# Probabilities divided ahead of the transposes, and values as the stationary operand

## The diff under test

The first turn computes as it did; its instructions stand in another order. In the other seven turns VectorE sums the exponentials of a tile over the keys and takes the reciprocals; GpSimd multiplies the tile by them in place, and TensorE then transposes finished probabilities. The values are the stationary side (128 x 32: two heads), the transposed probabilities the moving side (64 columns), so the product comes out with the head's features on the partitions, as the output projection wants it. VectorE's division of the results and the two transposes of them are gone in these turns. The columns of ones stand behind the 32 value columns of a pair and are read in the first turn only. The lists of all engines are in another order in every turn. The diff is cut to its core; the other turns and engines are reordered in the same manner.

```diff
--- before.py
+++ after.py
@@ -32,6 +32,7 @@
 ROWS = P // 4
 NR = P // ROWS
 NM = ROWS // HD
+PW = 2 * HD
 VW = HD + 1
 DFF = 1024
 NJ = DFF // P
@@ -325,7 +326,7 @@
             pool.wait_ge(zero_ok, 2)
             for a in ("self", "cross"):
                 for odd in range(2):
-                    pool.memset(w[a + "_v"][odd * S:(odd + 1) * S, :, :, odd * VW + HD:odd * VW + VW], 1.0).then_inc(zero_ok, 1)
+                    pool.memset(w[a + "_v"][odd * S:(odd + 1) * S, :, :, PW + odd:PW + odd + 1], 1.0).then_inc(zero_ok, 1)
             pool.wait_ge(zero_ok, N_ZERO)
...
-        inv_sum, c_tok = sb("inv_sum", NH), w["c_tok"]
+        inv_sum, first_inv, c_tok = sb("inv_sum", 2, NH), sb("first_inv", NH), w["c_tok"]
...
-        pT_ps, pT_ok, v_sum_ps, inv_ok, tok_ok, c_ps, c_ok = (sem(n) for n in ("pT_ps", "pT_ok", "v_sum_ps", "inv_ok", "tok_ok", "c_ps", "c_ok"))
+        inv_ok, prob_ok, first_tok_ok = (sem(n) for n in ("inv_ok", "prob_ok", "first_tok_ok"))
+        pT_ps, pT_ok, c_ps, c_ok = (sem(n) for n in ("pT_ps", "pT_ok", "c_ps", "c_ok"))
...
-            sp.wait_ge(v_sum_ps, tile(TURNS - 1, NP))
+            sp.wait_ge(c_ps, TILES + tile(TURNS - 1, NP))
...
+            def scale(n, k):
+                t = sc[:, k % 2, :, :, :].rearrange("q f i k -> q (f i) k")
+                pool.wait_ge(inv_ok, 2 * tile(n - 1, k) + 2)
+                pool.tensor_tensor(t, t, inv_sum[:, k % 2, :].unsqueeze(2).broadcast_to([P, NH, S]), ALU.mult).then_inc(prob_ok, 1)
+
...
             def turn(n, prev, nxt, entry_of=None):
 
+                last_inv_std(n, 0, prev)
+                add_bias(prev, 6)
+                next_scale(n, 0, nxt)
                 next_add_mask(n, 0, nxt)
-                add_bias(prev, 6)
-
-                last_inv_std(n, 0, prev)
+                add_bias(prev, 7)
 
                 last_inv_std(n, 1, prev)
-                next_add_mask(n, 1, nxt)
-                add_bias(prev, 7)
-
-                last_inv_std(n, 2, prev)
-                next_add_mask(n, 2, nxt)
-                inv_std_in(nxt if entry_of is None else entry_of)
                 add_bias(n, 0)
                 add_bias_in(nxt, 0)
+                next_add_mask(n, 1, nxt)
+                next_scale(n, 1, nxt)
+
+                last_inv_std(n, 2, prev)
+                add_bias(n, 1)
+                add_bias_in(nxt, 1)
+                next_add_mask(n, 2, nxt)
+                next_scale(n, 2, nxt)
+
+                last_inv_std(n, 3, prev)
+                inv_std_in(nxt if entry_of is None else entry_of)
+                add_bias(n, 2)
+                next_scale(n, 3, nxt)
+                next_add_mask(n, 3, nxt)
+
...
@@ -1056,10 +1083,13 @@
                                            kB[a][f, c, 2 * p + b, :, :].rearrange("f m k -> f (m k)"), start=True, stop=True)
                 mm.then_inc(sc_ps, 1)
 
-            def probs_T(n, k, nxt):
+            def probs_T(n, k, nxt, first=False):
                 if k + 1 < TILES or nxt is not None:
                     pe.wait_ge(mul_ok, tile(n, k) + 2)
-                pe.wait_ge(exp_ok, tile(n, k) + 1)
+                if first:
+                    pe.wait_ge(exp_ok, tile(n, k) + 1)
+                else:
+                    pe.wait_ge(prob_ok, tile(n - 1, k) + 1)
                 for half in range(2):
                     for i in range(NPAIR // 2):
                         mm = pe.transpose(ps[:, PT + half, i * P:(i + 1) * P],
@@ -1067,6 +1097,20 @@
                     mm.then_inc(pT_ps, 1)
 
             def times_v(n, k):
+                a, p = k // NP, k % NP
+                if p == 0:
+                    pe.wait_ge(v_ok[a], 2 * n + 2)
+                after(pe, c_ok, tile(n, k))
+                for half in range(2):
+                    pe.wait_ge(pT_ok, 2 * tile(n, k) + half + 1)
+                    for b in range(2):
+                        q = slice(b * S, (b + 1) * S)
+                        for i in range(NPAIR // 2):
+                            mm = pe.matmul(ps[i * PW:(i + 1) * PW, CX, half * P + b * S:half * P + (b + 1) * S], vP[a][:, 2 * p + b, half * NPAIR // 2 + i, 0:PW],
+                                           pT[:, half, i, q], start=True, stop=True)
+                mm.then_inc(c_ps, 1)
+
+            def first_times_v(n, k):
                 a, p = k // NP, k % NP
                 if p == 0:
                     pe.wait_ge(v_ok[a], 2 * n + 2)
@@ -1079,10 +1123,10 @@
                             q = slice(b * S, (b + 1) * S)
                             mm = pe.matmul(ps[q, CX, j * 2 * VW:(j + 1) * 2 * VW], pT[:, half, i, q], vP[a][:, 2 * p + b, j, :],
                                            start=True, stop=True)
-                mm.then_inc(v_sum_ps, 1)
-
-            def result_T(n, k):
-                pe.wait_ge(tok_ok, tile(n, k) + 1)
+                mm.then_inc(c_ps, 1)
+
+            def first_result_T(n, k):
+                pe.wait_ge(first_tok_ok, 2 * tile(n, k) + 2)
                 for half in range(2):
                     f = slice(half * P, (half + 1) * P)
                     mm = pe.transpose(ps[:, CX, f], c_tok[:, f], w["ident"][:, :])
...
 
             def turn(n, prev, nxt):
 
+                keys_ctx(n, 0, prev)
                 last_project(n, 0, prev)
-                keys_ctx(n, 0, prev)
 
                 probs_T(n, 0, nxt)
                 keys_ctx(n, 1, prev)
                 times_v(n, 0)
                 next_scores(n, 0, nxt)
                 values_ctx(n, 0)
-                result_T(n, 0)
+                last_project(n, 1, prev)
 
                 probs_T(n, 1, nxt)
-                last_project(n, 1, prev)
                 values_ctx(n, 1)
                 times_v(n, 1)
                 next_scores(n, 1, nxt)
+                norm_T_mid(n, 0)
+                queries_mid(n, 0)
                 norm_T_mlp(prev, n)
-                result_T(n, 1)
-                norm_T_mid(n, 0)
+                last_project(n, 2, prev)
                 hidden(prev, 0, nxt)
-                queries_mid(n, 0)
-                hidden(prev, 1, nxt)
-                last_project(n, 2, prev)
 
                 probs_T(n, 2, nxt)
-                hidden(prev, 2, nxt)
+                norm_T_mid(n, 1)
                 times_v(n, 2)
...
-            def copy_cT(n, k):
+            def copy_cT(n, k, first=False):
                 p = k % NP
-                act.wait_ge(c_ps, tile(n, k) + 1)
+                act.wait_ge(c_ps, 2 * tile(n, k) + 2 if first else TILES + tile(n, k) + 1)
                 act.activation(cT[:, :, p * P:(p + 1) * P], ps[:, CX, CT].rearrange("f (h q) -> f h q", h=2), ACT.Copy).then_inc(c_ok, 1)
...
                 for odd in range(2):
                     h = slice(odd * S, (odd + 1) * S)
                     r = row(("bv", "bv2")[a])[h, odd * P:(odd + 1) * P]
-                    op = dve.tensor_tensor(vP[a][h, 4 * half:4 * half + 4, :, odd * VW:odd * VW + HD],
+                    op = dve.tensor_tensor(vP[a][h, 4 * half:4 * half + 4, :, odd * HD:(odd + 1) * HD],
                                            ps[h, YB + half, :].rearrange("k (b i e) -> k b i e", b=4, e=HD),
                                            r.rearrange("k (i e) -> k i e", e=HD).unsqueeze(1).broadcast_to([S, 4, NPAIR, HD]), ALU.add)
                 op.then_inc(v_ok[a], 1)
@@ -1702,14 +1731,21 @@
                 dve.wait_ge(max_ok, tile(n, k) + 1)
                 dve.tensor_tensor(t, t, neg_max[:, k % 2, :].unsqueeze(2).broadcast_to([P, 2 * NPAIR, S]), ALU.add).then_inc(sub_ok, 1)
 
-            def normalize(n, k):
-
-                dve.wait_ge(v_sum_ps, tile(n, k) + 1)
-                heads = ps[:, CX, 0:NH * VW].rearrange("q (i v) -> q i v", v=VW)
-                dve.reciprocal(inv_sum[:, :], heads[:, :, HD:VW].rearrange("q i v -> q (i v)")).then_inc(inv_ok, 1)
-                dve.wait_ge(inv_ok, tile(n, k) + 1)
-                dve.tensor_tensor(c_tok[:, :].rearrange("q (i d) -> q i d", d=HD), heads[:, :, 0:HD],
-                                  inv_sum[:, :].unsqueeze(2).broadcast_to([P, NH, HD]), ALU.mult).then_inc(tok_ok, 1)
+            def row_sums(n, k):
+                t = sc[:, k % 2, :, :, :].rearrange("q b i k -> q (b i) k")
+                dve.wait_ge(exp_ok, tile(n, k) + 1)
+                dve.tensor_reduce(inv_sum[:, k % 2, :], t, AX, ALU.add).then_inc(inv_ok, 1)
+                dve.wait_ge(inv_ok, 2 * tile(n - 1, k) + 1)
+                dve.reciprocal(inv_sum[:, k % 2, :], inv_sum[:, k % 2, :]).then_inc(inv_ok, 1)
+
+            def first_normalize(n, k):
+                dve.wait_ge(c_ps, 2 * tile(n, k) + 1)
+                pairs = ps[:, CX, 0:NH * VW].rearrange("q (j v) -> q j v", v=2 * VW)
+                inv = first_inv[:, :].rearrange("q (j o) -> q j o", o=2)
+                dve.reciprocal(inv, pairs[:, :, PW:2 * VW]).then_inc(first_tok_ok, 1)
+                dve.wait_ge(first_tok_ok, 2 * tile(n, k) + 1)
```

(107 more changed lines are left out.)

454 lines of the change are left out of this document (185 added, 269 removed).

## The computation

```python
        def attention(q, k, v, mask):
            scores = jnp.einsum('bhqd,bhkd->bhqk', q, k) / jnp.sqrt(jnp.float32(HD))
            scores = scores * mask - 10000.0 * (1.0 - mask)
            probs = jax.nn.softmax(scores, axis=-1)
            return jnp.einsum('bhqk,bhkd->bhqd', probs, v)
        ln_out = layernorm(hidden_states, ln1_s, ln1_b)
...
        ctx = merge_heads(attention(split_heads(q), split_heads(k), split_heads(v), ltor_mask))
        attn_out = ctx @ w_ao + b_ao
        x = hidden_states + attn_out
        ln_out = layernorm(x, ln2_s, ln2_b)
...
        ctx = merge_heads(attention(split_heads(q), split_heads(k), split_heads(v), cross_mask))
        cross_out = ctx @ w_co + b_co
        x = x + cross_out
        ln_out = layernorm(x, ln3_s, ln3_b)
        mlp_out = gelu(ln_out @ w1 + b1) @ w2 + b2
        return x + mlp_out
```

## Baseline

| what | before |
|---|---|
| time, median of 3 runs (lowest to highest) | 1084.66 us (1083.53 to 1088.22) |
| time of the profiled execution | 1083.26 us |
| its span in the profile | 1081.4 us |
| TensorE busy, matmuls | 1006.8 us (93%) |
| TensorE busy, weight loads | 691.9 us (64%) |
| VectorE busy | 764.7 us (71%) |
| ScalarE busy | 525.8 us (49%) |
| GpSimd busy | 434.1 us (40%) |

### Its profile

One profiled execution on the slowest core, in us unless ns is written; L12 is line 12 of the kernel. 1 busy time (PEld: TensorE's weight loads), 2 busy tenths in 40 slices (PEclk: granted clock), 3 DMA queues, 4 the chain that ended last, 5 costly groups with the idle time before them and its releaser, 6 DMA issues. The chain is left out here.

```text
span 1081.4 us, 24322 instructions
## 1 busy us (share of the span) xinstructions
PE 1006.8 (93%) x9328; PEld 691.9 (64%) x9328; DVE 764.7 (71%) x1527; ACT 525.8 (49%) x1012; POOL 434.1 (40%) x387
## 2 busy tenths in 40 slices
PE   7997899999999999999999999998986998989967
PEld 5775667677677678778678678775463453553535
DVE  3784879766766766856756757854459798997965
ACT  4672464563663673573573582572421544525432
POOL 2122544533533443452442543441417517355260
PEclk9999899999999999999999999999998999999998
DMA  8230100000001002103000000210010001010010
GB/s 266 79 108 21 35 12 22 26 21 22 26 21 61 25 21 70 40 21 100 25 21 22 25 21 21 79 58 20 1 40 23 1 24 38 0 39 3 1 39 20
DMA packets 38003, 41.10 MB, mean 38 GB/s; under 512 B 8640, under 2 KB 33536, under 8 KB 37648
## 3 DMA queue, kind: packets, MB, share of 16 engines
q1 hardware_dynamic: 37776, 39.54, 11.4%
q0 software_dynamic: 128, 0.10, 0.0%
HBM read 31.25 MB, written 8.39 MB: 37 GB/s over the span
## 5 line engine op out<-in xcount | busy, mean ns | idle before, releaser
L792 POOL TENSOR_TENSOR head_area<-head_area,b_self_add 128x1024 f32<-128x1024 f32 x32 | 82.0, 2562 | 152.6 <-DVE head_area L1691 152.6
L792 POOL TENSOR_TENSOR head_area<-head_area 128x1024 f32<-128x1024 f32 x32 | 75.7, 2365 | 140.5 <-DVE head_area L1691 140.5
L2558 POOL TENSOR_TENSOR c_rs<-c_st,head_area 128x512 f32<-128x512 f32 x64 | 83.9, 1342 | 97.5 <-DVE c_st L3348 96.6
L1698 DVE TENSOR_REDUCE b_neg_max<-head_area 128x16 f32<-128x1024 f32 x64 | 77.9, 1217 | 40.8 <-POOL head_area L792 40.5
L1118 PE MATMUL ps<-b_hT_mlp,wl 128*128 128x512 f32 x224 | 105.3, 593 | 0.0
L1132 PE MATMUL ps<-w,b_act_g 128*128 128x256 f32 x448 | 102.7, 382 | 0.0
L1429 ACT ACTIVATE head_area<-head_area 128x1024 f32<-128x1024 f32 x64 | 68.0, 1062 | 53.6 <-DVE head_area L1703 53.5
L1132 PEld LDWEIGHTS ps<-w,b_act_g 128*128 128x128 f32 x448 | 83.0, 190 | 12.3 <-ACT b_act_g L1455 1.0
L1434 ACT ACTIVATE head_area<-ps 128x512 f32<-128x512 f32 x128 | 69.5, 596 | 39.7 <-PE ps L1065 39.2
L949 PE MATMUL ps<-head_area,wl 128*128 128x512 f32 x176 | 84.2, 602 | 0.6 <-ACT head_area L1394 0.6
L1703 DVE TENSOR_TENSOR head_area<-head_area,b_neg_max 128x1024 f32<-128x1024 f32 x64 | 80.2, 1253 | 1.0
(11 more groups left out here) (294 smaller groups left out, 2133.3 us busy)
## 6 DMA issues: line engine op xcount, KB each, us to landing
head_area<-x_mid SPq DMA_DIRECT2D x9, 512.0 KB, 3.8
wl<-in_wl SPq DMA_DIRECT2D x4, 1024.0 KB, 6.4
head_area<-in_ctxT SPq DMA_DIRECT2D x8, 512.0 KB, 4.3
x_mid<-b_x_out SPq DMA_DIRECT2D x8, 512.0 KB, 3.3
area<-in_wc SPq DMA_DIRECT2D x1, 2336.0 KB, 8.2
a_x_in<-in_x SPq DMA_DIRECT2D x16, 128.0 KB, 2.6
a_y_in<-in_ctx SPq DMA_DIRECT2D x16, 128.0 KB, 3.1
w<-in_w SPq DMA_DIRECT2D x2, 1024.0 KB, 9.7
```

The costliest lines, as they stand in the source:

```text
L792: pool.tensor_tensor(t, t, m.unsqueeze(1).broadcast_to([P, NH, S]), ALU.add).then_inc(add_ok, 1)
L1698: dve.tensor_reduce(neg_max[:, k % 2, :], t, AX, ALU.max, negate=True).then_inc(max_ok, 1)
L2558: pool.tensor_tensor(rs[:, i % BUFS, :], st[:, i % 3, :], rF[:, i // RS, :], ALU.mult).then_inc(rs_ok, 1)
```

## A guess before measuring

TensorE, busy for all 80 of 80 us, was taken to bound the kernel where the change acts. From 1084.7 us, 39 spared and 11 added for waits gave 1057 us, range 1038 to 1080.

## Measured

Faster: a run takes 1.3% less time than it did.

The changed kernel takes 1071.11 us (1069.59 to 1074.93, 4 runs) against 1085.14 us of the kernel before: a ratio of 0.9873, 95% interval 0.9838 to 0.9907. It is faster by 14 us, about half of the 28 us that 1057 would have meant; the direction was as forecast, and 1071 us lies in the range of 1038 to 1080. The profiled execution took 1069.59 us, its span is 1067.8 us.

What follows compares the result with a forecast made beforehand.

Steps and rivals of the forecast that it cites:

- its work fell as forecast: TensorE, per tile: result transposes spared 0.3 us, value products 0.4, together about 0.7; 39 us for 56 tiles.
- The added work: Per tile: a sum of 1.2 us on VectorE against two small operations removed, and a 2.4 us multiply on GpSimd.
- the term for waits: Longer way from scores to transposes, fixed lists and uneven tiles: some waits remain, 11 us taken off the gain.
- The opposing case: Column groups don't overlap, or GpSimd's probabilities end last in most tiles, over 0.9 us each: about 1097 us; slower, chance 0.13.
- the length of that way with 19 us: One tile's transposes to those two tiles on: estimated 17 us, against 19 us that TensorE gives.
- The other hinge: Value products: four on different column groups can run side by side, about a quarter of 1.97 us, with issue 0.65.

## Review

### Why the prediction was half right

**What it had right.** TensorE bounded the loop, and its work fell as forecast. Over the five loop turns that hold the same work before and after, the value products take 4.68 us per turn from start to start instead of 8.30, and the two transposes of each result, 2.00 us per turn, are gone: 0.45 and 0.25 us per tile (forecast 0.4 and 0.3), 39 us for 56 tiles. The added work was sized about right too: 1.22 us for the sum and 1.91 (forecast 2.4) for GpSimd's multiply.

**The step that failed** was the term for waits. The prediction took off 11 us; 39 us spared and 14 gained make it 25. It was also charged to the wrong thing: I looked for waits only on the way of a tile from scores to transposes, which the division makes longer. In the changed lists that way costs next to nothing: a kernel in the same lists with neither sums nor multiply still takes 1067.8 us, 3 less than the changed one's 1071.1 and within the spread of both, and a loop turn is 79 to 80 us in both (one of 81.2 without division).

**The main cause of the half gain** is that the same loop turns fell by 3.3 us where TensorE was spared 5.6: all its other matmuls, the same in number and shape, took 74.9 us per turn instead of 72.7. Over six loop turns that is 13.6 us (33.7 spared, 20.1 gained). The largest part, 1.06 us in every turn, lies between the transposes of normalized rows and the queries made from them: TensorE hands the rows to ScalarE, needs its copy back, and has nothing of its own between. The kernel before has a wide MLP product of 1.7 us there. Another 0.37 us is the same kind of gap, for VectorE's normalization; the rest is spread over gaps of some 0.1 us for which the trace names no neighbour. That this is not a matter of the division or of one list is shown by a kernel with the old lists, the new products and no division: its first five loop turns are 79.5 us, with 74.8 us for the other matmuls and the named waits at other places. Nor is it the length of the layer norms: with GpSimd's power taken out of their way the mean turn stayed within 0.2 us. Moving other work into the largest wait opened new ones for VectorE, ScalarE and GpSimd and made the kernel slower (1079.7 us). Why the loop turn ends at 79.5 us in such different lists, whether by chance or by a cycle through several engines, was not settled.

**The rest of the missing gain** lies at the ends, for which the prediction had no term of its own. Up to the first loop turn the changed kernel loses 5.5 us, in a second profile 7.3. The first turn computes what it did, but in its new order it takes 74.6 us instead of 67.1 from its first transposes on, and as long in two kernels without the multiply (74.4 and 74.5), though 71.4 in the one without the sums. The old order in that turn alone brings it to 69 to 71 us and makes the next 1.4 to 2.2 us longer. The last turn up to the first scan, counted over the same work, takes 0.8 us more, though its eight tiles should have spared 5.6; which of its waits does that was not tested. Together: 20.1 from the loop, less 0.8 in the last turn, less 5.5 ahead of the loop, is 13.8 of the 14 us.

**The opposing case** that I gave 13% was not idle: with the same work in the order of the kernel before the change takes 1256.8 us, 16% slower than before, a loop turn of 106 us. The division needs 3.6 us between a tile's exponentials and its transposes. The lists before leave 0.5 to 2.9 us there, all but the first tile of a turn, so TensorE waits for the multiply in seven of eight tiles, up to 6.5 us and 145 us in total; the changed lists leave 4.0 to 6.0 us. In GpSimd's own list the multiply stands too late, behind biases and a power that wait for other tiles, in one tile of eight only, where it starts 4.1 us after its reciprocals are ready. Without the multiply it took 1098.2 us, without the sums 1208.1, without both 1058.4. So the reordering is no ornament of the change; it is what makes the longer way of a tile free. (All engines' lists changed at once; which of them it takes was not tested apart.) I had compared the length of that way with 19 us, the mean over two tiles, where the time that each tile's place in the lists leaves is what counts. The reordering has a price as well: without any division the old lists are 9.4 us faster (1058.4 against 1067.8 us), nearly all of it in the first turn. That 1058.4 us is close to the forecast of 1057 is chance: that kernel leaves the division out.

**The other hinge**, that products on four column groups run side by side, was not put to a real test: the products got faster by what was forecast, and exchanging neighbours so that two on one group follow each other cost 0.04 us per tile. The weight loads may explain as much: 32 of them were busy for 1.01 us and are for 0.49. The Trainium skill, "TensorE: Matmul & The Clock Gate", section "LDWEIGHTS (loading the stationary operand)", says that the load goes by the number of columns, and here half the columns took half the time.

### What to carry to other kernels

When an engine is busy for the whole of a loop, work taken from it is an upper bound of the gain: the work was also what covered its round trips to its neighbours, and here two fifths of it were lost again. When an operation is put into a chain between two engines, price it against the time that the lists leave between producer and consumer at that point, tile by tile, not against its length or a mean: the same multiply cost nothing where 4 us and more were left, and 20 us of a turn where 0.5 to 2.9 were. And compare the lengths of turns in two profiles before a difference at one marker is believed, and see that the markers enclose the same work (here 2.7 us had moved across one); what came ahead differed by 6 us between two profiles of one kernel.

### What the hardware showed beyond that

VectorE's normalization (128x256, one tensor of SBUF and two scalars) takes 0.41 us, but once in each loop turn, where it starts 0.07 us after GpSimd's multiply, it takes until 0.15 us behind that one's end: 1.99 us. Without the multiply its longest was 0.81 us. It costs nothing here, as the run without the multiply shows. A line of the source view, with the least, median and longest duration in ns:

```profile
L1768 DVE TENSOR_SCALAR b_xc<-b_x_cur,b_mv,b_rstd x63: 319/406/1994, 113.4 to 725.6; 128x256 f32<-128x256 f32 x63
```

The Trainium skill, "SBUF — State Buffer", section "SBUF: two separate sides", describes a port pair that a GpSimd operation shares with a VectorE operation in a two-port mode (or with two inputs in SBUF), and that whoever starts first holds for its whole instruction. Whether the normalization runs in a two-port mode no run here shows; if it does, the wait is by that rule the rest of the multiply, and the trace agrees.

The granted clock, a mean over the two levels of 1.2 and 2.4 GHz, fell in or behind idle stretches of the first turn: it was 0.78 in the changed kernel and 0.91 in the kernel before over 120 to 140 us, and 0.83 against 1.00 over 160 to 180 us. In the changed kernel TensorE had waited 2.8 us (to 119.5 us) and 3.2 us (to 174.2 us) for VectorE's division. With the whole change in the old lists it was 0.89 over 390 to 470 us.
